# Key copies on ScalarE, routing weights in token order, and a table filled in four bands

## The diff under test

The two masked copies of the keys (`kT`) are made by ScalarE in two operations per row block, where GpSimd made them in one. The routing weights no longer travel through the table: they stay in token order in `share`, expert results are copied out unweighted, and VectorE weighs and adds the two rows of a token at the end, where GpSimd added the pair and VectorE added the sum. A row of the table is 257 values, where it was 258. The table is filled in four bands by place within every expert, two transfers and one semaphore per band, and the scatter of a group waits for its own band and for its slots, where it waited for the whole table and the weights. `EARLY` is 4, so the inverse deviations of row blocks 2 and 3 come from ScalarE as well. TensorE reads the number of a tile's expert one step earlier. The order of every engine's list is new.

```diff
-XW = E + 2
-FILLS = 10
+XW = E + 1
+FILLS = 2 * (B // 2)
-EARLY = 2
+EARLY = 4
...
 POOL_AT:
-  heads=[232, 248, 259, 290, 308, 389, 448, 488], weights=[356, 434, 530, 562], rows_out=[370, 465, 540, 572]
+  heads=[242, 248, 285, 307, 338, 395, 471, 489], weights=[385, 548, 557, 589], rows_out=[361, 450, 527, 568]
 SP_AT:
-  mrow=[68, 126, 294], ex=[75, 117, 127, 135], dn=[52], dx=[346, 353, 359, 365]
-  fill=[164, 183, 195, 221, 240, 252, 270, 282, 295, 334]
+  mrow=[76, 130, 181], ex=[58, 67, 131, 159], dn=[182], dx=[117, 123, 139, 152]
+  fill=[248, 269, 352, 368, 424, 440, 488, 504]
...
 def fill(i):
-    lo, hi = FILL * i // FILLS, FILL * (i + 1) // FILLS
+    g, k = divmod(i, 2)
     if i == 0:
         sp.wait_ge(pool_const, 6)
-    sp.dma_start(xs[lo * P:hi * P].rearrange("(i p) c -> p i c", p=P),
-                 pad[:, :].unsqueeze(1).to_broadcast([P, hi - lo, XW])).then_inc(filled, 16)
+    sp.dma_start(xs[0:NEX * CAP].rearrange("(e t p) c -> t p e c", p=P, t=CAP // P)[i],
+                 pad[:, :].unsqueeze(1).to_broadcast([P, NEX, XW])).then_inc(filled[g], 16)
+    if i == FILLS - 1:
+        sp.dma_start(xs[NEX * CAP:FILL * P], pad[:, :]).then_inc(filled[g], 16)
...
 def row_weights(g):
-    if g >= 2:
-        pool.wait_ge(xs_in[g - 2], 2 * GB * 16)
-    pool.tensor_copy(xrow[:, q0:q0 + GB, :, E].bitcast(I32), tok[:, b0:b0 + GB, :])
...
-        last = pool.tensor_tensor(xrow[:, q0:q0 + GB, c, E + 1], part[:, :, 0], part[:, :, 1], ALU.add)
+        last = pool.tensor_tensor(share[:, b0:b0 + GB, c], part[:, :, 0], part[:, :, 1], ALU.add)
...
 def rows_out(g):
-    if g == 0:
-        pool.wait_ge(filled, 16 * FILLS)
-    pool.wait_ge(weight_ok, g + 1)
+    pool.wait_ge(filled[g], 48 if g == NG - 1 else 32)
+    b0, q0 = GB * g, GB * (g % 2)
+    if g >= 2:
+        pool.wait_ge(xs_in[g - 2], 2 * GB * 16)
+    pool.wait_ge(slot_ok, g + 1)
+    pool.tensor_copy(xrow[:, q0:q0 + GB, :, E].bitcast(I32), tok[:, b0:b0 + GB, :]).then_inc(tok_ok, 1)
+    pool.wait_ge(tok_ok, g + 1)
...
-def pairs(b):                                                # GpSimd
-    pool.wait_ge(yt_in[b], 16)
-    pool.tensor_tensor(yt[:, b, 0], yt[:, b, 0], yt[:, b, 1], ALU.add).then_inc(pair_ok, 1)
...
+def key_parities(b):                                         # ScalarE
+    if b == 0:
+        act.wait_ge(in_const, 16)
+    act.wait_ge(in_k[b], 16)
+    for e in range(2):
+        last = act.activation(kT[:, b, e].rearrange("p c s -> p (c s)"), k_sb[:, b].rearrange("p c s -> p (c s)"),
+                              ACT.Copy, scale=par[:, e:e + 1])
+    last.then_inc(kT_ok, 1)
...
 def expert_out(j):
-    dve.tensor_scalar(y_ex[:, j % YR, :], pM[:, 0:E], xg[:, j % XR, E + 1:E + 2], None,
-                      ALU.mult).then_inc(ey_ok, 1)
+    dve.tensor_copy(y_ex[:, j % YR, :], pM[:, 0:E]).then_inc(ey_ok, 1)

 def final_out(b):
-    dve.wait_ge(pair_ok, b + 1)
+    if b == 0:
+        dve.wait_ge(weight_ok, NG)
+    dve.wait_ge(yt_in[b], 16)
     dve.wait_ge(y_ok, b + 1)
-    dve.tensor_tensor(o_sb[:, b, :], y_sb[:, b, :], yt[:, b, 0], ALU.add).then_inc(o_ok, 1)
+    dve.scalar_tensor_tensor(out=y_sb[:, b, :], in0=yt[:, b, 0], scalar=share[:, b, 0:1], in1=y_sb[:, b, :],
+                             op0=ALU.mult, op1=ALU.add).then_inc(added, 1)
+    dve.wait_ge(added, b + 1)
+    dve.scalar_tensor_tensor(out=o_sb[:, b, :], in0=yt[:, b, 1], scalar=share[:, b, 1:2], in1=y_sb[:, b, :],
+                             op0=ALU.mult, op1=ALU.add).then_inc(o_ok, 1)
```

More of the change, by code:

```diff
@@ L42 @@
 ROWS = 32
-EARLY = 2
[L45 to L94, removed]
+EARLY = 4
+END = 900
+PE_AT = dict(qk_cols=[23, 27, 51, 53, 59, 60, 91, 93], scores=[29, 128, 148, 170, 188, 202, 219, 234, 249, 267, 287,
+             318, 337, 352, 367, 390], gates=[37, 75, 113], gate_cols=[89, 160, 182], outputs=[136, 156, 166, 196,
+             211, 227, 257, 261, 282, 297, 310, 333, 376, 378, 418, 420], wmax=[140, 200], o_cols=[183, 215, 245,
+             278, 314, 372, 399, 469], x2_cols=[277, 295, 362, 386, 452, 453, 532, 534], logits=[303, 413, 462, 540],
+             up=[304, 327, 342, 356, 381, 387, 401, 407, 422, 439, 463, 471, 486, 500, 506, 518, 523, 541, 557, 562,
+             572, 581, 586, 611], places=[326, 435, 478, 556], down=[347, 363, 395, 414, 428, 431, 455, 458, 474,
+             479, 482, 511, 529, 536, 544, 548, 551, 567, 577, 591, 595, 602, 606, 625], xt=[610, 615, 620, 629, 639,
+             648, 657, 667, 676, 686, 695, 705, 714, 724, 733, 742, 752, 761, 771, 780, 790, 799, 809], eup=[616,
+             621, 630, 640, 649, 659, 668, 677, 687, 696, 706, 715, 725, 734, 743, 753, 762, 772, 781, 791, 800, 810,
+             818], ht=[628, 638, 647, 656, 666, 675, 685, 694, 704, 713, 723, 732, 741, 751, 760, 770, 779, 789, 798,
+             808, 817, 826, 834], edn=[634, 643, 653, 662, 672, 681, 691, 700, 710, 719, 728, 738, 747, 757, 766,
+             776, 785, 794, 804, 813, 822, 831, 838])
@@ new lines @@
+ACT_AT = dict(parity=[20, 23, 28, 33, 36, 39, 42, 46], qk_cols=[27, 31, 57, 58, 62, 63, 95, 96], logs=[52, 90, 151],
+              gate_cols=[98, 174, 185], decays=[111, 121, 131, 141, 175, 193, 203, 226, 246, 260, 290, 308, 324, 345,
+              350, 374], decays2=[116, 126, 136, 146, 180, 198, 210, 231, 251, 265, 295, 315, 340, 355, 361, 383],
+              whi=[156, 158, 164, 167, 169, 172, 215, 401, 409, 416, 425, 436, 463, 483], outputs=[161, 208, 242,
+              275, 304, 368, 396, 460], heads=[189, 222, 256, 284, 320, 379, 447, 472], norms=[236, 238, 278, 288,
+              329, 388, 459, 479], scales=[240, 244, 282, 302], xhi=[270, 273, 313, 338, 393, 443, 523, 528],
+              x2_cols=[279, 300, 366, 398, 454, 457, 535, 537], tanh=[330, 336, 370, 372, 389, 391, 408, 423, 446,
+              451, 470, 476, 492, 507, 512, 526, 530, 549, 563, 569, 578, 587, 592, 615], route=[332, 432, 480, 546],
+              xt=[612, 617, 623, 632, 641, 651, 660, 669, 679, 688, 698, 707, 717, 726, 736, 745, 754, 764, 773, 783,
+              792, 802, 811], etanh=[621, 626, 635, 645, 654, 663, 673, 682, 692, 701, 711, 720, 730, 739, 748, 758,
+              767, 777, 786, 796, 805, 815, 823], ht=[630, 640, 649, 658, 668, 677, 687, 696, 706, 715, 725, 734,
+              743, 753, 762, 772, 781, 791, 800, 809, 819, 828, 836])
@@ new lines @@
+DVE_AT = dict(stats=[14, 16, 26, 35, 38, 40, 46, 48], xn=[21, 24, 33, 43, 54, 56, 78, 82], means=[30, 32, 74, 76, 80,
+              84, 88, 90], gates=[58, 97, 165], wmax=[85, 92, 113, 127, 129, 135, 153, 187], gate_w=[118],
+              scores=[121, 142, 160, 181, 197, 212, 228, 243, 262, 282, 300, 327, 346, 361, 384, 398], wscales=[147,
+              203], wlo=[193, 209, 217, 220, 223, 226], norms=[233, 234, 270, 287, 326, 383, 454, 477],
+              variances=[237, 239, 279, 289, 334, 391, 462, 482], residual=[249, 255, 292, 320, 369, 414, 490, 507],
+              x2=[267, 268, 308, 332, 390, 433, 521, 523], xlo=[273, 276, 358, 367, 407, 447, 528, 531], route=[306,
+              420, 465, 542], ranks=[310, 423, 467, 545], features=[337, 351, 376, 380, 394, 403, 410, 435, 455, 458,
+              478, 496, 500, 514, 517, 534, 538, 555, 568, 576, 581, 598, 602, 617], route2=[341, 438, 484, 559],
+              places=[355, 444, 504, 564], shared=[450, 524, 572, 631], tables=[585], efeat=[623, 628, 637, 647, 656,
+              666, 675, 685, 694, 703, 713, 722, 732, 741, 751, 760, 769, 779, 788, 798, 807, 817, 825], eout=[640,
+              650, 659, 669, 678, 688, 697, 706, 716, 725, 735, 744, 754, 763, 773, 782, 791, 801, 810, 820, 828,
+              835, 843], final=[873, 877, 881, 884, 888, 891, 895, 899])
@@ new lines @@
+POOL_AT = dict(rstd=[17, 20, 29, 40, 43, 46, 50, 53], gate_w=[23], means=[32, 36, 77, 80, 84, 88, 91, 95], mask=[105,
+               112, 119, 126, 164, 186, 193, 219, 234, 254, 280, 302, 313, 320, 333, 356], elo=[224, 412, 419, 429,
+               436, 443, 507, 520], heads=[242, 248, 285, 307, 338, 395, 471, 489], rstd2=[259, 263, 299, 327, 382,
+               426, 513, 517], rows_out=[361, 450, 527, 568], weights=[385, 548, 557, 589], results=[643, 652, 662,
+               671, 681, 690, 700, 709, 718, 728, 737, 747, 756, 766, 775, 784, 794, 803, 813, 822, 831, 838, 845])
@@ L97, in due @@
+SP_AT = dict(up=[52, 77, 83, 114], ex=[58, 67, 131, 159], mrow=[76, 130, 181], Z=[87, 93, 100, 107, 146, 168, 174,
+             200, 215, 232, 262, 283, 290, 302, 314, 338], dx=[117, 123, 139, 152], dn=[182], fill=[248, 269, 352,
+             368, 424, 440, 488, 504], xg=[599, 602, 605, 608, 611, 614, 617, 620, 623, 626, 629, 632, 659, 669, 678,
+             687, 697, 706, 716, 725, 735, 744, 754], yt=[863, 866, 869, 872, 875, 878, 881, 884])
 def due(t, ticks):
@@ L205, in build @@
         pad = sb("pad", [P, XW])
+        share = sb("share", [P, B, 2])
         held = sb("held", [P, 3, NEX])
@@ L258, in build @@
         in_dn, in_dx = sem("in_dn"), sem("in_dx")
```

(22 more changed lines are left out.)

## The program it belongs to

```python
# x: (8, 128, 256), ctx: (8, 128, 256); 16 heads of 16; 8 experts of width 176, two per token
def mlstm(q, k, v):                       # k = v = ctx
    ig, fg = cat(q, k, v) @ Wi + bi, cat(q, k, v) @ Wf + bf
    log_D = lower_triangle(cumsum_differences(log_sigmoid(fg)) + ig)
    m = max(log_D, -1)
    C = (q @ k.T) / sqrt(16) * exp(log_D - m)
    h = C / (maximum(abs(C.sum(-1)), exp(-m)) + EPS) @ v
    return layernorm_per_head(h) * ln_scale

def ffn(x):                               # 1024 tokens
    top_p, top_i = top_k(softmax(x @ gate_w.T), 2)
    y = sum over both choices of top_p * (silu(x @ fc1[e].T) * (x @ fc2[e].T)) @ proj[e].T
    shared = silu(x @ s_fc1.T) * (x @ s_fc2.T) @ s_proj.T
    return y + sigmoid(x @ s_gate.T) * shared

x = x + mlstm(layernorm(x), ctx, ctx)
x = x + ffn(layernorm(x))
```

## The kernel as it stood

| what | value |
|---|---|
| time, median of 3 runs | 242.24 us (239.94 to 243.57) |
| the profiled execution | 240.4 us, span 238.6 us |
| busy, share of the span | TensorE 75%, VectorE 68%, GpSimd 60%, ScalarE 54% |
| the chain that ended last | TensorE 36%, VectorE 22%, GpSimd 21%, DMA 7% |
| DMA busy share, 40 to 80 us | 0.96 |
| DMA busy share, 100 to 150 us | 0.21 at most |
| TensorE busy, 150 to 200 us | 45.55 us of 50 |

### Profiler output for the unedited kernel

The page is one execution under the profiler, slowest core; times in us unless marked ns, Lnnn a source line. Parts: engine busy times, 40 slices in busy tenths (PEclk is TensorE's granted clock), DMA queues, the critical chain, the costliest instruction groups (busy, mean ns, idle before and its releaser), DMA issues.

```text
span 238.6 us, 4917 instructions
## 1 busy us (share of the span) xinstructions
PE 179.9 (75%) x1505; PEld 139.3 (58%) x1505; DVE 162.3 (68%) x413; ACT 129.1 (54%) x352; POOL 143.0 (60%) x197
## 2 busy tenths in 40 slices
PE   0867589679569596699899959886999999997000
PEld 0635457457457475487587838764687888885000
DVE  2789686998575999969998798872345545543034
ACT  2132397797866899788697304212465565552000
POOL 6889951320786898689678987740034444444264
PEclk9976655555555779799999988998899999999755
DMA  6999974699999879820001000223433333110295
GB/s 204 356 280 351 404 298 173 207 281 252 257 315 280 236 270 278 318 91 0 3 0 65 29 0 22 69 90 86 115 110 113 113 95 112 45 68 22 62 282 184
DMA packets 28409, 38.98 MB, mean 163 GB/s; under 512 B 3036, under 2 KB 21344, under 8 KB 28384
## 3 DMA queue, kind: packets, MB, share of 16 engines
q1 hardware_dynamic: 25504, 33.60, 45.5%
q0 software_dynamic: 1872, 4.22, 5.1%
q10 hardware_dynamic: 1008, 0.85, 1.3%
HBM read 24.68 MB, written 14.89 MB: 166 GB/s over the span
## 4 chain that ended last, share of the span: by engine, by line
PE 36%; DVE 22%; POOL 21%; issue 8%; DMA 7%; ACT 3%; SPq 1%; ACTq 1%; DVEq 0%; POOLq 0%
PE pQ L1284 9%; PE pM L1306 8%; PE pQ L1161 7%; DVE Z L864 6%; POOL xs L526 5%; POOL kT L446 3%; PE pT L1266 2%; POOL hst L505 2%; DMA Z<-ys 2%; PE pO L1177 2%; ACT Z L626 2%; DMA bias_sb<-bias_g 2%; PE pU L1243 2%; DVE x_sb L888 2%; POOL rstd L441 1%
## 5 line engine op out<-in xcount | busy, mean ns | idle before, releaser
L533 POOL DMA_INDIRECT ys<-w_ex,kT x23 | 22.6, 983 | 41.8 <-DVE w_ex L1035 41.8
L626 ACT ACTIVATE Z<-Z,a_tm 128x128 f32<-128x128 f32 x128 | 39.3, 388 | 5.6 <-POOL Z L495 5.6
L1243 PE MATMUL pU<-x2T,up 128*128 128x256 f16 x264 | 34.6, 289 | 9.7 <-DVE w_up L1006 9.7
L1243 PEld LDWEIGHTS pU<-x2T,up 128*128 128x128 f16 x264 | 26.2, 103 | 16.4 <-DVE w_up L1006 7.0
L1161 PE MATMUL pQ<-q_sb,kT 32*128 32x128 f32 x256 | 28.3, 384 | 9.3 <-DVE Z L864 9.3
L1161 PEld LDWEIGHTS pQ<-q_sb,kT 32*128 32x128 f32 x256 | 24.3, 277 | 14.5 <-issue 8.5
L495 POOL TENSOR_SCALAR_AFFINE_SELECT Z<-Z 128x1024 f32<-128x1024 f32 x16 | 17.9, 1120 | 16.3 <-DMA Z<-m_rows 16.3
L864 DVE SCALAR_TENSOR_TENSOR Z<-pQ,Z 128x512 f32<-128x512 f32 x32 | 20.5, 683 | 9.3 <-PE pQ L1161 6.0
L1024 DVE SCALAR_TENSOR_TENSOR w_ex<-w_ex,pQ 128x176 f32<-128x176 f32 x23 | 7.8, 338 | 26.8 <-ACT w_ex L717 26.8
L1284 PE MATMUL pQ<-ex,w_ex 128*128 x138 | 25.3, 321 | 0.8 <-issue 0.8
L1257 PE MATMUL pD<-w_dn,w_up 128*128 128x256 f32 (+1 forms) x96 | 25.5, 399 | 0.0
(11 more groups left out here) (172 smaller groups left out, 376.9 us busy)
## 6 DMA issues: line engine op xcount, KB each, us to landing
Z<-m_rows SPq DMA_DIRECT2D x16, 512.0 KB, 5.4
xs<-pad SPq DMA_DIRECT2D x5, 903.0 KB, 8.9
xs<-pad SPq DMA_DIRECT2D x5, 774.0 KB, 8.6
kT<-xs SPq DMA_DIRECT2D x23, 129.0 KB, 2.1
w_ex<-up_ex SPq DMA_DIRECT2D x4, 704.0 KB, 7.7
wd_ex<-down_ex SPq DMA_DIRECT2D x4, 512.0 KB, 8.9
Z<-ys SPq DMA_DIRECT2D x8, 256.0 KB, 5.0
x_sb<-x SPq DMA_DIRECT2D x8, 128.0 KB, 4.3
```

What stands on the lines that cost most here:

```text
L533: pool.indirect_dma_start(out=ys[:, :], out_offset=bass.IndirectOffsetOnAxis(ap=to, axis=0), in_=y_ex[:, j % YR, :], in_offset=None, bound ...
L626: last = act.activation(Z[:, n % ZB, i, :], Z[:, n % ZB, i, :], ACT.Exp, bias=a_tm[:, h:h + 1], scale=-1.0)
L1243: last = pe.matmul(pU[n % 2][:, w * TOK:(w + 1) * TOK], up16[:, c, a, w, kk, :], x2T[:, g % 2, part_x, kk, :], start=(kk == 0 and i == 0), ...
```

## Expected

GpSimd, serving several stages in fixed order, and VectorE behind it were taken to bound the changed places. Gains of 1.5 + 3 + 1 = 5.5 us off 242.24 gave 236.8 us, range 230.5 to 242.5 in 8 cases of 10.

## On the chip

The kernel now needs 3.6% more time.

The changed kernel takes 250.4 us (248.71 to 252.53), against 241.75 us for the kernel before, measured beside it. The ratio is 1.0365, interval 1.0305 to 1.0424, so it is 3.65% slower.

What follows compares the result with a forecast made beforehand.

Steps and rivals of the forecast that it cites:

- The step that failed: Middle, where masks wait on maxima loads: the fills leave that stretch, the last expert weights enter it; nothing counted.
- The front: Key copies, 8.3 us on GpSimd, go to mostly idle ScalarE, so the first mask starts earlier; about 1.5 us gained.
- the limit that was named: Front: the first mask can start earlier only once its maxima have landed; counted within the 1.5 us.
- The end: After the expert loop: 823 ns pair sums and an engine hop fall away for one more VectorE operation; about 1 us.
- The expert loop: Expert stage, bound by TensorE: it keeps its length, so no gain or loss is counted.
- The term that stayed away: GpSimd from 121.62 us to the last scatter: earlier group 1 scatter, later last-group weights, fewer powers; 3 us gained.
- the shared products on TensorE: Against the 3 us term: shared products still to be done can spill into the expert loop; no separate size.
- The rival that was named: First 60 us: earlier expert weights delay maxima, two 5.55 us waits, about 247 us; slower by over 2% had 0.11.

## Looking back

### Why the prediction was wrong

The forecast was 236.8 us, 230.5 to 242.5; the kernel takes 250.4 us, 3.65% slower than before.

**The step that failed.** The prediction took the fills for a mere move in time: they "leave that stretch", the crowded first part, and nothing was counted for them where they go. But the change also gave them another layout. For each partition a band writes eight rows of 1028 bytes that lie 1024 x 1028 = 1,052,672 bytes apart, 1 MiB and 4 KiB, and writes with that step were slow here. The packets of the SyncE queue took 133.7 us per DMA engine where they took 108.6, for the same 33.6 MB; the fills' own packets took 53.4 us of it, where they took 29.4. That is the main cause of the slower kernel. With 1152 rows per expert, which changes the step to 1,184,256 bytes and leaves the order of the lists, the awaited events and the bands as they are, the packets took 113.6 us and the kernel 238.03 us, a ratio of 0.9809 (0.9643 to 0.9975) against 1.0365 with the step of the change. The layout hurts without the rest of the change as well: with bands alone the kernel before rose to a ratio of 1.0537, and with 1152 rows per expert it was back at 1.0031 (0.9847 to 1.0215). The edit of 1152 rows also shifts where scatters and tile reads fall in the table. The kernel before made those with the 1024-row spacing and was not slow, and the packets of the tile reads took 10.8 us in the changed kernel and 11.4 before.

**How slow fills reached the end.** The fills are off the chain themselves. But a table of maxima was issued 0.5 us after the second fill and took 17.84 us to land; with 1152 rows per expert it took 10.73 us. And the scatter of group 0 landed 12.58 us after its last part was started (9.56 us with 1152 rows), behind six fills. ScalarE waits for that scatter before it converts row block 4, since the buffer is shared, and everything behind it in ScalarE's list waits too: TensorE was busy 1.56 us between 110 and 120 us, before 8.73 us. The first expert tile reached TensorE at 176.60 us; before at 164.44, and with 1152 rows at 165.36. Of the 11.24 us between the two changed kernels, 7.11 are the shorter load of maxima and 3.02 the shorter scatter.

**Steps near a power of two.** The Trainium skill, "DMA: Bandwidth & Descriptors", section "Latency and other measured facts", tells of copies between tensors in HBM that run at about half rate when their rows lie 4 or 8 MiB apart, and says that 4 KiB of padding on the 4 MiB restored the full rate. No run here has a step of exactly a power of two, so the first half is not tested. The second does not carry over to this kernel: at 1 MiB and 4 KiB the packets took 133.7 us, at 1 MiB and 8 KiB 123.4 us, and the step of 1,184,256 bytes brought 113.6 us. The case of the Trainium skill has 16 KiB per partition in a tile, this one stores rows of 1 KiB from on-chip memory. Why the step matters inside the memory is not shown by any run here.

**The terms that were right.** The front: 1.5 us forecast for the key copies leaving GpSimd, 0.96 us measured at the first mask (25.93 against 26.89 us), which then waited 2.67 us for its maxima, the limit that was named. The end: 1 us forecast for weighing on VectorE in place of pair sums, and from the last landing of expert results to the end of the span it took 13.2 us against 14.5, 1.3 us less. The expert loop was forecast to keep its length: from the first tile to that landing 59.7 us in both.

**The term that stayed away.** 3 us were forecast from scattering group 1 ahead of the heads of row block 6 and from weights behind the last scatter; the shared products on TensorE were named against it, without a price of their own. The reordering happened as described: that scatter started at 135.47, ahead of the power at 140.45, and the last weights came at 169.66, after the last scatter. Yet even with 1152 rows the first expert tile came 0.92 us later than before, though the last mask was 4.55 us ahead (89.16 against 93.71).

The wait for the scatter of group 0 is one part of that: ScalarE waited 6.01 us for it with 1152 rows, behind the six fills; the DMA engines were 82% busy from 100 to 120 us, where they were 11% busy before. But it is not all. The scatter of group 2, later, still began 3.27 us ahead of before (143.20 against 146.47). And with the old fill put back in the changed kernel, where ScalarE waited only 0.41 us for the scatter of group 0, the whole way from the last mask to the first expert tile took 70.24 us against 70.73. There the scatter of group 2 came 6.03 us sooner after the last mask than before (46.73 against 52.76 us), partly perhaps because the masks themselves were 6.45 us late and other work went on meanwhile. From that scatter to the first expert tile it took 23.51 us against 17.97, and 5.54 us were lost again; with 1152 rows this stretch took 22.16. The logits of the last group reached VectorE 5.14 us after the scatter of group 2 began, in both runs, where it was 0.11 us before, and the chain ahead of them goes through 4.46 us of shared products on TensorE in both. So the forecast gain came and was lost behind the scatter of group 2, to work that the prediction named and did not price. That it was the shared products is read from the chain; no run moved them.

**The rival that was named.** The strongest way to a slower kernel was said to be the early expert weights, which would delay the maxima in the first 60 us, at 247 us. That sum is short: two waits of 5.55 us on 242.24, with the gains gone, make 253.3 us. The fifth mask did wait 8.24 us, where it had waited 5.55, but the ninth mask was 3.79 us ahead of before. So the weights were not the cause, though the loss did come in part through a wait for maxima. When the old fills were put back in the changed kernel, weights and fills met there, masks waited up to 10.11 us, and the time was that of before (ratio 1.0031).

### What to carry to other kernels

A transfer that is "moved" should be read for its addresses too: work out the step between the rows that one partition writes, and be wary of a step like the two that were slow here, 4 and 8 KiB above 1 MiB; a spare tile of 128 rows per expert gave back 5.6 points of the ratio. When a background transfer is put between short ones that someone waits for, price it by the wait of the next transfer in the queue, not by its own landing. Look up who reuses the buffer that a scatter reads, since that engine waits for the scatter's landing. And when work is pushed back in one engine's list, give it a price where it ends up: what this change gained ahead of the scatter of group 2 went again behind it.

### What the runs showed of the hardware that was not expected

The same 33.6 MB took 108.6 to 114.2 us of packet time with steps of 132 KB or 1.18 MB, 123.4 and 125.7 us at 1 MiB and 8 KiB, and 133.7 us at 1 MiB and 4 KiB. So a step 4 KiB further from 1 MiB, made by one unused value per row, was worth 10.3 us of packet time in the changed kernel, and its ratio fell from 1.0365 to 1.0006. A packet of a fill took 103 ns on average in the changed kernel, 68 with 1152 rows and 56 before. Six fills of about 1 MB in a row held SyncE itself for 25.66 us of issuing, 4.3 us each on average, and 18.31 us with 1152 rows; a fill issued alone took 0.47 us.
